# Second attention's operands: projection two tiles ahead, VectorE and ScalarE one tile apart

### What is the reference?

```python
qkv = x @ w_qkv.T + b_qkv
q, k, v = jnp.split(qkv, [q_dim, q_dim + kv_dim], axis=-1)
...
q = apply_rope(q, 0)
k = apply_rope(k, 0)
k = jnp.repeat(k, GROUP, axis=1)
scores = jnp.einsum('bhqd,bhkd->bhqk', q, k) / math.sqrt(HEAD_DIM)
...
x = _layernorm(x + ...)      # before and after each sublayer
```

### What does the change do?

TensorE issues projections 0 to 2 ahead of the transposes of tile 0, and from there projection t + 2 ahead of the transposes of tile t. VectorE's loop is cut into bias, rotation and low parts, and the bias of tile t + 1 (for the last tiles the rotation too) is issued ahead of the low parts of tile t. ScalarE's loop is cut into high parts and evacuations, in a written-out order. The statistics move behind the last rotation on VectorE, the square root behind the last evacuation on ScalarE. Of the four early maxima, TensorE and VectorE do the first two ahead of the last transposes' evacuation and the other two behind it. No buffer is added and no operation is removed.

```diff
--- before.py
+++ after.py
@@ -724,14 +724,8 @@
                     last.then_inc(s_ek, 1)
 
                 ob = A1O
-                for t in range(T):
-                    bt = b * T + t
-                    if t:
-                        q_operands(t - 1)
-                        k_operands(t - 1)
-                    if t == 1:
-                        ln_std(("F0", 1) if b == 0 else ("A1", 0))
-                    act.wait_ge(s_rot, bt + 1)
+                def high_parts(t):
+                    act.wait_ge(s_rot, b * T + t + 1)
                     r = rot[t % 2][:, 0:NH * HD].rearrange("p (h d) -> p h d", d=HD)
                     o = Qs[t % 2][:].rearrange("p h (k d) -> p h k d", d=HD)
                     for k in (0, 2):
@@ -740,7 +734,19 @@
                     o = (Ks0, Ks1)[t % 2][:].rearrange("p h (k d) -> p h k d", d=HD)
                     nc.scalar.activation(o[:, :, 0, :], r, ACT.Identity)
                     nc.scalar.activation(o[:, :, 1, :], r, ACT.Identity).then_inc(s_qhi, 1)
+
+                high_parts(0)
+                q_operands(0)
+                high_parts(1)
+                k_operands(0)
+                high_parts(2)
+                q_operands(1)
+                k_operands(1)
+                high_parts(3)
+                q_operands(2)
+                k_operands(2)
                 q_operands(T - 1)
+                ln_std(("F0", 1) if b == 0 else ("A1", 0))
 
                 def max_hi(i):
 
@@ -1180,39 +1186,55 @@
                                                         AX.X)
                     last.then_inc(s_mx, 1)
 
-                for t in range(T):
+                def biased(t):
                     bt = b * T + t
                     dve.wait_ge(s_q, bt + 1)
                     if t >= 2:
                         dve.wait_ge(s_v, bt - 1)
+                    nc.vector.tensor_tensor(qkv[t % 2][:], ps[:, pb + 2 * (t % 2):pb + 2 * (t % 2) + 2, :].rearrange(
+                        "p a n -> p (a n)")[:, 0:QKV1], bq1[:], ALU.add).then_inc(s_qe, 1)
+
+                def rotated(t):
+                    bt = b * T + t
                     x, r = qkv[t % 2], rot[t % 2]
-                    nc.vector.tensor_tensor(x[:], ps[:, pb + 2 * (t % 2):pb + 2 * (t % 2) + 2, :].rearrange(
-                        "p a n -> p (a n)")[:, 0:QKV1], bq1[:], ALU.add).then_inc(s_qe, 1)
                     dve.wait_ge(s_qe, bt + 1)
-
                     nc.vector.tensor_tensor(rope(t2[:]), rope(x[:, 0:QK])[:, :, :, ::-1], table(sinb, t), ALU.mult)
                     if t >= 2:
                         dve.wait_ge(s_qhi, bt - 1)
                     nc.vector.tensor_tensor(rope(r[:]), rope(x[:, 0:QK]), table(cosb, t), ALU.mult).then_inc(s_cos, 1)
                     dve.wait_ge(s_cos, bt + 1)
                     nc.vector.tensor_tensor(r[:], r[:], t2[:], ALU.add).then_inc(s_rot, 1)
-                    if t == T - 1:
-                        for p in range(0, EARLY_A):
-                            maxima(p, 2)
-
+
+                def low_parts(t):
+                    bt = b * T + t
                     dve.wait_ge(s_qhi, bt + 1)
                     dve.wait_ge(s_rot, bt + 1)
+                    r = rot[t % 2]
                     rq = r[:, 0:NH * HD].rearrange("p (h d) -> p h d", d=HD)
                     o = Qs[t % 2][:].rearrange("p h (k d) -> p h k d", d=HD)
                     nc.vector.tensor_tensor(o[:, :, 1, :], rq, f32(o[:, :, 0, :]), ALU.subtract)
                     rk = r[:, NH * HD:].rearrange("p (h d) -> p h d", d=HD)
                     o = (Ks0, Ks1)[t % 2][:].rearrange("p h (k d) -> p h k d", d=HD)
                     nc.vector.tensor_tensor(o[:, :, 2, :], rk, f32(o[:, :, 0, :]), ALU.subtract).then_inc(s_qlo, 1)
-                    if t == 0:
-                        ln_stats(last_key, last_x)
+
+                biased(0)
+                rotated(0)
+                biased(1)
+                low_parts(0)
+                rotated(1)
+                biased(2)
+                rotated(2)
+                low_parts(1)
+                biased(3)
+                low_parts(2)
+                rotated(3)
+                ln_stats(last_key, last_x)
+                low_parts(3)
+                for p in range(EARLY_A):
+                    maxima(p, 2)
+                k_operands(T - 1)
                 for p in range(EARLY_A, EARLY):
                     maxima(p, 2)
-                k_operands(T - 1)
 
                 def max_lo(v):
 
@@ -1555,10 +1577,12 @@
                                                        f32(src.rearrange("p a n -> p (a n)")), ident[:])
                         last.then_inc(s_tq, 1)
 
-                for t in range(T):
-                    project(t)
-                    if t:
-                        operands(t - 1)
+                project(0)
+                project(1)
+                for t in range(T - 1):
+                    if t + 2 < T:
+                        project(t + 2)
+                    operands(t)
 
                 def max_scores(p, u):
 
@@ -1588,9 +1612,11 @@
                 pe.wait_ge(s_eq, 16 * b + 8)
                 pe.wait_ge(s_ek, T * b + 2)
                 pe.wait_ge(s_qe, T * (b + 1))
-                for p in range(EARLY):
+                for p in range(EARLY_A):
                     max_scores(p, 2)
                 operands(T - 1)
+                for p in range(EARLY_A, EARLY):
+                    max_scores(p, 2)
                 pe.wait_ge(s_eq, 16 * (b + 1))
                 pe.wait_ge(s_ek, T * (b + 1))
                 def max_rows(v):
```

### Where does the old version spend its time?

The page is one execution under the profiler, slowest core; times in us unless marked ns, Lnnn a source line. Parts: engine busy times, 40 slices in busy tenths (PEclk is TensorE's granted clock), DMA queues, the critical chain, the costliest instruction groups (busy, mean ns, idle before and its releaser), DMA issues. The chain is left out here.

```text
span 693.3 us, 8696 instructions
## 1 busy us (share of the span) xinstructions
PE 627.0 (90%) x3256; PEld 470.0 (68%) x3256; DVE 444.2 (64%) x738; ACT 345.2 (50%) x579; POOL 85.3 (12%) x135
## 2 busy tenths in 40 slices
PE   4889999999999999988789899886898889998996
PEld 3667888888888888877455446774554457887775
DVE  3787625333555333376787775568977977856686
ACT  3665554333434333336246586262555845876870
POOL 2120000000000000031212343012232520000000
PEclk9999999999999999999789999999999989999998
DMA  7702222232132222100000040000000013114131
GB/s 262 282 1 91 91 92 92 95 101 103 63 110 111 99 92 76 30 1 1 0 3 3 3 153 1 1 1 0 4 2 3 4 47 112 41 60 139 61 107 61
DMA packets 14710, 45.06 MB, mean 65 GB/s; under 512 B 3144, under 2 KB 3656, under 8 KB 14160
## 3 DMA queue, kind: packets, MB, share of 16 engines
q1 hardware_dynamic: 14672, 44.57, 18.6%
HBM read 42.20 MB, written 2.10 MB: 64 GB/s over the span
## 5 line engine op out<-in xcount | busy, mean ns | idle before, releaser
L771 ACT ACTIVATE Pt<-ps 128x512 f32<-128x512 f32 (+1 forms) x176 | 85.6, 563 | 33.5 <-PE ps L1622 26.7
L1401 PE MATMUL ps<-XTh,fwh 128*128 128x512 f32 x224 | 88.3, 394 | 0.0
L1402 PE MATMUL ps<-XTh,fwl 128*128 128x512 f32 x224 | 88.3, 394 | 0.0
L1403 PE MATMUL ps<-XTl,fwh 128*128 128x512 f32 x224 | 88.3, 394 | 0.0
L1173 DVE TENSOR_REDUCE mtok<-ps 128x2 f32<-128x1024 f32 x64 | 68.1, 1085 | 25.8 <-PE ps L1576 25.1
L885 DVE TENSOR_TENSOR fwl<-raw,fwh 128x1536 fp32r<-128x1536 f32 x28 | 49.2, 1756 | 43.9 <-ACT fwh L599 43.5
L589 POOL TENSOR_SCALAR_AFFINE_SELECT Pt<-Pt 128x256 f32<-128x256 f32 (+1 forms) x96 | 50.0, 526 | 111.5 <-ACT Pt L771 111.0
L599 ACT ACTIVATE hhi<-hh 128x512 fp32r<-128x512 f32 x28 | 17.7, 633 | 82.2 <-DVE hh L1119 82.2
L1119 DVE TENSOR_TENSOR hh<-sg,ps 128x512 f32<-128x512 f32 x28 | 19.3, 688 | 60.2 <-PE ps L1403 60.1
L599 ACT ACTIVATE fwh<-raw 128x1536 fp32r<-128x1536 f32 x28 | 41.6, 1486 | 25.0 <-PE ps L1403 25.0
L1573 PE MATMUL ps<-Kop,Qop 128*128 128x384 f32 (+1 forms) x128 | 44.8, 435 | 10.1 <-DVE mtok L1173 5.6
(11 more groups left out here) (279 smaller groups left out, 1339.1 us busy)
## 6 DMA issues: line engine op xcount, KB each, us to landing
raw<-in_w_ffn SPq DMA_DIRECT2D x28, 768.0 KB, 4.4
raw<-in_w_moe SPq DMA_DIRECT2D x32, 256.0 KB, 2.8
raw<-in_w_qkv SPq DMA_DIRECT2D x5, 768.0 KB, 4.5
xT<-in_xT SPq DMA_DIRECT2D x2, 1024.0 KB, 8.9
xs<-in_x SPq DMA_DIRECT2D x2, 1024.0 KB, 10.1
raw<-in_w_o SPq DMA_DIRECT2D x4, 512.0 KB, 3.6
out<-xs SPq DMA_DIRECT2D x8, 256.0 KB, 2.4
bo<-in_bo SPq DMA_DIRECT2D x2, 256.0 KB, 6.3
```

The source lines that it names most:

```text
L771: nc.scalar.activation(Pt[gg % 2][:, UO[u] + a * w:UO[u] + (a + 1) * w], ps[:, EXP_BANK[n_u], 0:w], ACT.Exp, scale=SCALE1).then_inc(s_p, 1)
L1401: mm(out, lh, rh, start=first, stop=False)
L1402: mm(out, ll, rh, start=False, stop=False)
L1403: return mm(out, lh, rl, start=False, stop=last)
```

### How long did it take before?

| | |
|---|---|
| time, median of 3 runs | 694.79 us (693.86 to 696.17) |
| profiled execution, its own time | 695.02 us |
| its span | 693.3 us |
| TensorE / VectorE / ScalarE / GpSimd busy | 627.0 / 444.2 / 345.2 / 85.3 us |
| mean granted TensorE clock | 0.975 of full speed |
| operand stage, batch 0 | 298.4 to 337.0 us from the span's start |
| operand stage, batch 1 | 436.0 to 475.9 us |

### Faster or slower?

The kernel now needs 1.4% less time.

The change takes 682.88 us, median of 4 runs (682.36 to 686.26), beside 695.13 us for the kernel before: ratio 0.9859, 95% interval 0.982 to 0.9897. The profiled execution took 682.36 us, its span is 680.7 us. Its 10 runs lie between 682.36 and 691.10 us.

The account below looks back on a forecast made before the run. The prediction took a round trip per tile to bound the operand stage, and VectorE after the change. A gain of 5.1 us per batch, about 10 us in all less a little for clock and later waits, gave 685.2 us, range 682.5 to 688.8.

Parts of the forecast that it names:

- the 10.2 us: Operand stages of the second attention, both batches: the first wide maximum comes 5.1 us earlier in each, about 10 us in all.
- VectorE should bind, and idles about 4 us: Operand stage after the change: VectorE sets the pace with 24.9 us of work left and still idles about 4 us.
- The 5.1 us per batch: Operand stage: the first wide maximum of batch 0 starts near 332.0 instead of 337.12 us; batch 1 gains the same.
- The prediction's walk through the queues: Operand stage, new order: VectorE idles for projections 1 and 3, ScalarE's copies at tile 1, and around the last transposes.
- The statistics are still on VectorE's path: Operand stage: the statistics, 2.46 us for the larger part, leave tiles 0 and 1 but stand ahead of the last low parts.
- the clock and later waits: Margin on the whole gain: a little of the about 10 us, 0.6 us, left for TensorE's clock and later waits.
- From there VectorE paces it: From the first wide maximum on: order unchanged and VectorE sets the pace, so the 5.1 us gained per batch should stay.

### Why was the prediction right, and where it was off?

**The main cause.** The time fell because the round trip of a tile between TensorE, VectorE and ScalarE is overlapped with the next tile's in the new order. The stage that makes the second attention's operands, counted from its first bias addition to the first of the wide maxima (VectorE's reductions over 1024 columns), went from 34.1 us to 30.2 us in batch 0 and to 28.7 us in batch 1, the same to 0.1 us in two traces of each kernel; that is 9.3 us of the 12.6 us between the first two spans. Of the 9.3 us some 7.7 are the overlap and 1.6 the clock (below). Neither half of the order gives this by itself. With TensorE's order alone the stages took 34.7 and 35.1 us and the kernel 696.6 us beside 694.6: the wait that was covered came back as 1.28 and 3.97 us ahead of the later tiles, since VectorE still finished one tile before it started the next. With VectorE's and ScalarE's order alone the stages took 43.7 and 42.1 us and the kernel 713.3 us: VectorE waited 9.32 us for a projection that stood behind the transposes waiting for VectorE. What the split of the early maxima gives, and VectorE's order without ScalarE's, was not run apart.

**The direction and the range were right, the place in the range partly by luck.** About 10 us less were forecast, 685.2 us, with 682.5 to 688.8; 682.88 us was measured, and 686.89 us when the change was run a second time beside the kernel before. The stages, on which the forecast rested, gave 9.3 of the 10.2 us that it counted for them. The other 3.3 us between the first two spans came from stretches that the change does not touch (below); without them the time would have been some 686 us, an estimate (682.88 + 3.3).

**"VectorE should bind, and idles about 4 us" held for the idle time.** Between its first bias addition and the first wide maximum, VectorE's waits sum to 5.0 us in batch 0 and 3.4 us in batch 1 of the changed kernel, and its busy time in the stage is what it was. That VectorE alone binds does not show: in the second trace TensorE is busy as long as VectorE in batch 1 (24.84 us each, of 28.70) and longer in batch 0 (26.35 and 24.92 us, of 30.20), and the end of the stage is still a round trip, from VectorE's last rotation over ScalarE's high parts and the bank that these keep full to the last transposes, for which VectorE waits.

**The 5.1 us per batch was a mean of two different sizes**, 3.9 and 5.5 us. The prediction's walk through the queues did not name a wait of TensorE, 2.2 us for a bank that ScalarE empties only behind the high parts of tile 3. In batch 0 the granted clock fell to half behind that wait, 16 transposes took 3.16 us instead of 1.91, and VectorE waited 2.43 us for the last keys instead of 0.89.

**"The statistics are still on VectorE's path" was wrong.** They stand ahead of the last low parts, but TensorE doesn't ask for these until that bank wait and the first two pairs' early scores are behind it: the last low parts were done 0.7 us before TensorE started on them in batch 0, 0.35 us in batch 1. With the statistics and ScalarE's square root put back at tile 0 of the new order the stage took 30.11 us at a clock of 1.00, where the change's took 28.70 us. So their place is worth 1.4 us per batch, some 2.9 of the 9.3 us.

**The clock entered the sum only as a small margin, and is a larger part of it.** The forecast took 0.6 us off the 10.2 us for the clock and later waits; the clock added to the gain. With TensorE's two waits of 2.1 us filled with matmuls that nothing uses, in the kernel before, the clock stayed at 1.00 in the stage, the stage took 32.55 instead of 34.15 us, and the kernel 691.08 instead of 694.35 us. So 1.6 us of each old stage were the price of the lower clock behind the waits, and of the 5.45 us in batch 1 the other 3.85 us are the overlap itself. In batch 0, where the clock fell in both orders, the whole 3.88 us are.

**"From there VectorE paces it" held only at full clock.** The stretch from the first wide maximum to the first exponential took 17.6 us at 1.00 and 20.6 us at 0.67. Over the two batches that made 38.2 us in both traces of the kernel before, 36.1 us in one trace of the change and 41.1 us in the other. So the 2.1 us which this stretch gave in the first pair are not shown to be the change's. Neither are the 1.9 us behind the first exponential of batch 1: that end took 199.8 and 200.0 us in the old order, 197.9 and 197.1 us in the new one, but also 197.1 us in the old order with the waits filled and 200.9 us in the new order with the statistics put back. Here the first comparison, 12.2 us by its medians, was kind to the change; the second gave 7.5 us. The stages' 9.3 us lie between. What decides in which batch the longer fall lies was not settled.

### What carries over to other kernels?

Where an item goes around several in-order engines, walk the queues of all of them before moving one: a deeper order on TensorE alone was worth nothing here, and the offset of VectorE and ScalarE alone cost 19 us. Move work that nobody waits for to where its engine idles anyway, and look for the wait that the new order makes, here for a bank. Cut both spans at common events and compare the granted clock of each piece before a difference is put down to the change; pieces with the same instructions differed by 3 us.

### What did the runs show of the hardware?

TensorE's granted clock fell to 0.50, which is 1.2 of 2.4 GHz, within 1.2 us of the end of waits of no more than 2.2 us (at 317 to 321 us and 457 to 461 us in the kernel before, at 325 to 329 us after the change). Waits as long did not always bring a fall: behind those of 2.10 and 2.06 us ahead of the first tile's transposes in the kernel before, and behind that of 2.17 us in batch 1 after the change, it stayed at 1.00. Matmuls that compute nothing useful, put into the waits of the kernel before, kept it at 1.00 in the stage and made the kernel 0.5% faster. In the stretch of wide maxima TensorE waits for VectorE no longer than 0.8 us at a time, and there the clock stayed at 0.50 for some 13 us (338 to 351 us in the kernel before), for some 3.5 us (466 to 469 us after the change), or did not fall.

The Trainium skill, in "TensorE: Matmul & The Clock Gate", section "What's actually happening", says of this that "the default state is throttled, and activity releases the throttle", and that there are two levels. On the levels the traces agree, since 1 us slices away from a change of level show 0.50 or 1.00 and nothing between; which of them is the default no run here shows. The Trainium skill's section "Loop structure matters more than you think", on the same page, says that the loop nest decides whether matmuls run at the upper level. The traces agree in the stage: it ran at 1.00 in batch 1 of the new order and at a mean of 0.84 with only TensorE's part of that order undone. They do not in the stretch behind it, where the same loop had means of 1.00 and 0.91 in one execution of the changed kernel and 0.67 twice in another.
